# A new layout and order of the first attention stage, and earlier threshold steps in the second stage, of a three-stage kernel

### What is the reference?

```python
x = x + attention_0(layernorm(x), ctx)      # stage 1: 16 query heads of 128, 4 key/value heads, rmsnorm of q and k
x = x + ffn_0(layernorm(x))                 # stage 2: 2048 hidden values, the top 204 of each row are kept
x = x + attention_1(layernorm(x), ctx)      # stage 3: 16 heads of 32
x = x + mix_1(layernorm(x))

# attention_0
q = (h @ Wq + bq).reshape(b, s, 16, 128).transpose(0, 2, 1, 3)
k = (ctx @ Wk + bk).reshape(b, se, 4, 128).transpose(0, 2, 1, 3)
v = (ctx @ Wv + bv).reshape(b, se, 4, 128).transpose(0, 2, 1, 3)
k, v = repeat(k, 4), repeat(v, 4)
q, k = rmsnorm(q) * qn_w, rmsnorm(k) * kn_w
p = softmax(q @ k.T / sqrt(128) + mask)
out = (p @ v) @ Wo

# ffn_0
z = x_flat @ ternary(W_syn).T + b_syn
thresh = top_k(z, 204)[:, -1:]
hidden = where(z >= thresh, relu(z), 0)
out = layernorm(x + hidden @ ternary(W_out).T + b_out) * gamma + beta
```

### Which lines change?

In the first stage:

- The 400 score rows of a key head and a batch (4 heads x 100) are taken as three tiles of 128 rows. The last 16 rows of each of the four key heads are taken together, 32 rows each, in one more tile per batch (`R`, `TR`). There are three score banks and four probability tiles, all of 128 rows.
- The sums of squares of four heads go into strips of 32 partitions of one bank (`ss`); one square root and one reciprocal serve four heads; four matmuls of 32 rows spread them to 128 partitions (`bc`). VectorE multiplies the queries by them; ScalarE writes them with the weight applied. GpSimd no longer scales queries.
- The output product is computed once per group, transposed, 128 output columns at a time over 400 rows (`oT`), and turned back by transposes (`o`).
- One buffer of four sets holds the query weight and the output weight in turn, 1 MB per set, loaded again in each group.
- The projected context has two buffers, key and value projections are split into halves (`Ka`, `Va`) that are placed between other work, and the order is new on every engine.

In the second stage the first threshold and the first two steps of tile t+1 are computed within the extraction of tile t, so four counts instead of six remain in the tile's own part; the last step is changed by at most DAMP, and the check of the count allows one more or less by a wider band. The third stage is not changed.

```diff
 def order_a(part):
...
-    for h in range(NH):
-        todo.append(("qss", h))
-        if h + 2 < NH:
-            todo.append(("q", h + 2))
+    for h in range(2, NH):
+        todo.append(("q", h))
+        if h % 4 == 0:
+            todo.append(("ss", h // 4 - 1))
+        if h > 4 and h % 4 == 2:
+            todo.append(("bc", h // 4 - 1))
...
+        else:
+            todo += S_(0, 0) + [("T", j - 1, KV - 1, 2)] + S_(0, 1, 2) + [("V", j, 1)] + only(ahead, ("cT", n, 0), ("cT", n, 1))
+            todo += [("PV", j - 1, KV - 1), ("R", j)] + only(ahead, ("cT", n, 2), ("cT", n, 3)) + [("Va", j, 2)] + T_(0, 0, 1)
+            todo += [("V", j, 2)] + T_(0, 2) + [("TR", j, 1)]
+            todo += S_(1, 0, 1, 2) + [("PV", j, 0)] + only(ahead, ("Ka", n, 0)) + T_(1, 0, 1) + only(ahead, ("K", n, 0), ("Ka", n, 1)) + T_(1, 2)
+            todo += S_(2, 0, 1, 2) + [("PV", j, 1)] + only(ahead, ("K", n, 1)) + T_(2, 0, 1) + only(ahead, ("Ka", n, 2), ("K", n, 2)) + T_(2, 2)
+        todo += S_(3, 0, 1, 2) + [("PV", j, 2)] + only(ahead, ("Va", n, 0)) + T_(3, 0, 1) + only(ahead, ("V", n, 0), ("kT", n, 0), ("kT", n, 1))
+        todo += only(ahead, ("Va", n, 1), ("kT", n, 2), ("kT", n, 3)) + only(ahead and last, ("V", n, 1))
+    todo += [("T", GB - 1, KV - 1, 2), ("oTa", 0)]
...
+    todo += [("oT", 0), ("oT", 1), ("o", 0), ("oT", 2), ("o", 1), ("oT", 3), ("o", 2)]
...
@@ the loads
+            def load_queries(n):
+                sp.dma_start(wq_set(n), Wq[:, n * D:(n + 1) * D].rearrange("(c p) n -> p c n", p=P)).then_inc(w_ld[n], 16)
+
+            def load_out(n):
+                sp.dma_start(wo_set(n), Wo[:, n * P:(n + 1) * P].rearrange("(h p) n -> p h n", p=P)).then_inc(w_ld[n], 16)
...
+                    if j == 0:
+                        for n in range(4):
+                            sp.wait_ge(pj_full, pjn.at(part, g, ("q", 4 * n + 3)) + 1)
+                            load_out(n)
...
+                if part == 1:
+                    for n in range(4):
+                        sp.wait_ge(pj_full, pjn.at(part, g, ("oT", n)) + 1)
+                        load_queries(n)
...
@@ VectorE, the query norms
-                        nc.vector.reciprocal(rs[:, (h - 1) % 2, :], rs[:, (h - 1) % 2, :]).then_inc(qr_set, 1)
...
+                    for a in halves:
+                        nc.vector.reciprocal(rs[:, a * GT // 2:(a + 1) * GT // 2], rs[:, a * GT // 2:(a + 1) * GT // 2]).then_inc(rs_set, 1)
...
+                    for r in range(4):
+                        at = qo_head(4 * n + r)
+                        nc.vector.tensor_tensor(at, rs_bank[r][:, 0:GT].rearrange("p (j s) -> p j s", j=GB), at, ALU.mult).then_inc(q_set, 1)
...
@@ TensorE
-                    nc.tensor.matmul(ssb[:, 0:GT], ones[:], sq[:, h % 2, :], start=True, stop=True).then_inc(ss_full, 1)
...
+                    for r in range(4):
+                        last = nc.tensor.matmul(tb[n % 2][r * LEFT:(r + 1) * LEFT, 0:GT], ones[:, 0:LEFT], sq[:, r, :], start=True, stop=True)
...
+                    for r in range(4):
+                        at = slice(r * LEFT, (r + 1) * LEFT)
+                        last = nc.tensor.matmul(rs_bank[r][:, 0:GT], rows32[at, :], rs[at, :], start=True, stop=True)
...
-                    nc.tensor.matmul(sc[r % 2][0:S, 0:E], qo[:, h, j * S:(j + 1) * S], kn[:, j % 2, i, :], start=True,
-                                     stop=True).then_inc(s_full, 1)
...
+                    nc.tensor.matmul(sc[t][:, 0:E], qo_rows(j, slice(i * HPK * S + t * P, i * HPK * S + (t + 1) * P)), kn[:, j % 2, i, :], start=True,
+                                     stop=True).then_inc(s_full, 1)
...
+                    for i in range(KV):
+                        end = (i + 1) * HPK * S
+                        last = nc.tensor.matmul(pj_bank(part, u)[i * LEFT:(i + 1) * LEFT, 0:E], qo_rows(j, slice(end - LEFT, end)), kn[:, j % 2, i, :],
+                                                start=True, stop=True)
...
-                        last = nc.tensor.matmul(av[0:S, :], qo[:, h, j * S:(j + 1) * S], wo[:, h, :], start=h == 0,
...
+                        last = nc.tensor.matmul(pj_bank(part, ("oT", c))[:, 0:GT], wo_set(c)[:, h, :], qo_head(h), start=h == 0,
...
@@ the second stage, VectorE
+                if e == EVALS - 2:
+                    link(nc.vector.tensor_scalar(near[:], off[:], -DAMP[e], DAMP[e], ALU.max, ALU.min))
+                    link(nc.vector.scalar_tensor_tensor(off[:], off[:], 1.0, near[:], ALU.mult, ALU.subtract))
...
+                if more_z:
+                    first_try(t + 1)
                 link(nc.vector.scalar_tensor_tensor(below[:], z[k], cut[:], z[k], ALU.is_lt, ALU.mult), wait=False)
+                if more_z:
+                    next_try(t + 1, 0)
...
                 nc.vector.tensor_scalar(cut[:], thr[:], 0.0, None, ALU.max).then_inc(flag_set, 1)
+                if more_z:
+                    next_try(t + 1, 1)
...
-                nc.vector.tensor_scalar(bad[:], vsum[:], float(2 * TOPK - 1 - N), None, ALU.not_equal).then_inc(bad_set, 1)
+                nc.vector.tensor_scalar(bad[:, 0:1], vsum[:], float(2 * TOPK - 2 - N), None, ALU.is_lt).then_inc(bad_set, 1)
+                nc.vector.tensor_scalar(bad[:, 1:2], vsum[:], float(2 * TOPK - N), None, ALU.is_gt).then_inc(bad_set, 1)
```

More of the change, by code:

```diff
@@ L308, in _ @@
                 evict_keys(0, 0, 0, i)
-            evict_x(0, 0)
-            act.wait_ge(q_in, 16 * Q_LOADS)
+            for j in (0, 2):
+                evict_x(0, 0, j)
+            act.wait_ge(qw_set, 2)
             for h in range(2):
-                square_query(0, 0, h, pj[h])
+                evict_query(0, 0, h)
+                square_query(0, 0, h)
             def body(part, g):
[L315 to L322, removed]
+                for h in range(2, NH):
+                    evict_query(part, g, h)
+                    if h % 4 == 0:
+                        query_root(part, g, h // 4 - 1)
+                    square_query(part, g, h)
                 for j in range(GB):
@@ new lines, in context, with squares @@
+                    def context(c):
+                        if ahead:
+                            evict_one(part, g, j + 1, c)
+                    def squares(e):
+                        if ahead:
+                            square_key(n, e)
+                    if j == 0:
+                        query_root(part, g, 3)
+                        exponent(0, 0)
+                        exponent(0, 1)
+                        context(0)
+                        exponent(0, 2)
+                        context(2)
+                        evict_probs(part, g, j, 0, 0)
+                        evict_probs(part, g, j, 0, 2)
+                        exponent_left()
+                        squares(0)
+                    else:
+                        evict_probs(part, g, j - 1, KV - 1, 2)
+                        exponent(0, 0)
+                        exponent(0, 1)
+                        exponent(0, 2)
+                        context(0)
+                        exponent_left()
+                        context(2)
+                        evict_probs(part, g, j, 0, 0)
+                        evict_probs(part, g, j, 0, 2)
@@ new lines, in body @@
+                    for t in range(TILES_A):
+                        exponent(1, t)
+                    evict_probs(part, g, j, 1, 0)
+                    if j:
+                        squares(0)
+                    evict_probs(part, g, j, 1, 2)
+                    for t in range(TILES_A):
+                        exponent(2, t)
+                    squares(1)
+                    evict_probs(part, g, j, 2, 0)
+                    evict_probs(part, g, j, 2, 2)
+                    squares(2)
@@ L360, in body @@
+                    if ahead:
+                        key_root(n)
                     if part == 1 and j == GB - 2:
                         ln_root(g + 2)
+                    for t in range(TILES_A):
+                        exponent(3, t)
+                    evict_probs(part, g, j, 3, 0)
+                    if ahead:
+                        evict_keys(part, g, j + 1, 0)
+                        evict_keys(part, g, j + 1, 2)
                 evict_probs(part, g, GB - 1, KV - 1, 2)
                 if part == 1:
-                    evict_x(1, g)
+                    evict_x(1, g, 0)
@@ L399, in layer_norm, with norm_apply @@
                 dve.wait_ge(rstd_set, n)
-                for j in range(GB):
+            def norm_apply(*batches):
+                for j in batches:
                     nc.vector.tensor_scalar(xn[:, j, :], x_in[:, j, :], mv[:, j, 0:1], rstd[:, j:j + 1],
@@ L452, in _ @@
             key_inverse(0)
-            for e in range(EN):
+            for e in range(2):
                 evict_value(0, 0, 0, e, 0)
@@ new lines, in evict_out, with add_out @@
+                def evict_out(c):
+                    key = ("oT", c)
+                    dve.wait_ge(pj_full, pjn.at(part, g, key) + 1)
```

(139 more changed lines are left out.)

512 lines of the change are left out of this document (248 added, 264 removed).

### Where does the old version spend its time?

One profiled execution on the slowest core, in us unless ns is written; L12 is line 12 of the kernel. 1 busy time (PEld: TensorE's weight loads), 2 busy tenths in 40 slices (PEclk: granted clock), 3 DMA queues, 4 the chain that ended last, 5 costly groups with the idle time before them and its releaser, 6 DMA issues. The chain is left out here.

```text
span 4753.0 us, 64430 instructions
## 1 busy us (share of the span) xinstructions
PE 4372.9 (92%) x19386; PEld 2359.9 (50%) x19386; DVE 2836.4 (60%) x6599; ACT 1947.6 (41%) x4308; POOL 493.0 (10%) x412
## 2 busy tenths in 40 slices
PE   7999999999999999999999488888599999999998
PEld 4544445444455445444545244444355555555555
DVE  6446447445464464474454478888556666666665
ACT  2333333323333333333233466666245555555554
POOL 1001001001010010010010112121220000000000
PEclk9999999999999999999999699999799999999999
DMA  3000000000000000000000200000321111111110
GB/s 123 17 20 11 27 13 9 27 20 17 17 14 17 20 11 27 11 10 27 20 10 6 99 23 32 27 33 24 109 68 33 33 33 33 33 33 33 33 33 9
DMA packets 73137, 141.85 MB, mean 30 GB/s; under 512 B 7449, under 2 KB 10749, under 8 KB 71764
## 3 DMA queue, kind: packets, MB, share of 16 engines
q1 hardware_dynamic: 72916, 139.19, 9.5%
HBM read 119.51 MB, written 19.66 MB: 29 GB/s over the span
## 5 line engine op out<-in xcount | busy, mean ns | idle before, releaser
L329 ACT ACTIVATE a_p<-a_p,a_low 100x361 f32<-100x361 f32 x512 | 302.0, 590 | 574.6 <-DVE a_low L491 574.2
L660 PE MATMUL a_av<-a_wo,a_qo 128*100 128x512 f32 x1024 | 446.7, 594 | 2.4 <-DVE a_qo L474 1.3
L588 PE MATMUL a_pj<-a_xT,a_wq 128*128 128x400 f32 x1024 | 371.5, 508 | 20.8 <-DVE a_qo L466 20.0
L633 PE MATMUL a_sc<-a_kn,a_qo 128*100 128x361 f32 x1024 | 366.2, 481 | 22.1 <-DVE a_low L491 22.1
L887 ACT ACTIVATE b_sgn<-b_w_raw,b_nt 128x2048 bf16<-128x2048 f32 x150 | 300.0, 2000 | 183.0 <-DVE b_nt L1002 136.4
L606 PE MATMUL a_pj<-a_wk,a_cT 128*121 128x512 f32 x768 | 353.8, 604 | 18.3 <-ACT a_cT L260 11.4
L1201 PE MATMUL b_o<-b_w_out,b_hT 128*128 128x512 f32 x800 | 352.3, 598 | 18.9 <-DVE b_y L1071 18.9
L1924 PE MATMUL c_pj<-c_wvT,c_cT 128*121 128x512 f32 x768 | 352.2, 594 | 0.0
L284 ACT COPY a_pT<-a_tb 121x300 f32<-121x300 f32 x256 | 101.8, 398 | 603.6 <-PE a_tb L641 603.6
L622 PE MATMUL a_pj<-a_wv,a_cT 128*121 128x512 f32 x768 | 346.2, 594 | 0.0
L1921 PE MATMUL c_pj<-c_cT,c_wkT 128*128 128x361 f32 x1024 | 343.4, 473 | 0.0
(11 more groups left out here) (240 smaller groups left out, 6998.9 us busy)
## 6 DMA issues: line engine op xcount, KB each, us to landing
a_c_in<-in_ctx_dram SPq DMA_DIRECT2D x32, 484.0 KB
c_c_in<-in_ctx_dram SPq DMA_DIRECT2D x32, 484.0 KB
c_f_in<-in_L_ffn_factors_dram SPq DMA_DIRECT2D x8, 1024.0 KB, 5.6
a_c_in<-in_ctx_dram SPq DMA_DIRECT2D x32, 238.0 KB
c_c_in<-in_ctx_dram SPq DMA_DIRECT2D x32, 238.0 KB
a_x_in<-in_x_dram SPq DMA_DIRECT2D x8, 800.0 KB
a_x_res<-in_x_dram SPq DMA_DIRECT2D x32, 200.0 KB
x<-a_x_res SPq DMA_DIRECT2D x32, 200.0 KB
```

What stands on the lines that cost most here:

```text
L329: nc.scalar.activation(p[:, r, 0:E], p[:, r, 0:E], ACT.Exp, bias=low[:, r:r + 1], scale=-1.0, accum_out=tot[:, r:r + 1]).then_inc(exp_set, 1)
L588: last = nc.tensor.matmul(pj_bank(part, u)[:, 0:GT], wq[:, c, h * HD:(h + 1) * HD], xT[:, c, :], start=c == 0, stop=c == DC - 1)
L633: nc.tensor.matmul(sc[r % 2][0:S, 0:E], qo[:, h, j * S:(j + 1) * S], kn[:, j % 2, i, :], start=True, stop=True).then_inc(s_full, 1)
L660: last = nc.tensor.matmul(av[0:S, :], qo[:, h, j * S:(j + 1) * S], wo[:, h, :], start=h == 0, stop=h == NH - 1)
```

### How fast was the old version?

| what | value |
|---|---|
| median of three runs | 4763.23 us |
| the profiled execution's own time | 4755.19 us |
| its span | 4753.0 us |
| mean granted TensorE clock | 0.97 of full |
| busy TensorE, VectorE, ScalarE, GpSimd | 92%, 60%, 41%, 10% of the span |
| first stage, roughly | 0 to 2620 us |
| second stage, roughly | 2620 to 3340 us |
| third stage, roughly | 3340 to 4753 us |

### What was predicted before the run?

The prediction took TensorE to bound the first stage (busy 2303 of 2460 us). Work 190, gaps 60 and second stage 25 us sum to 275 us, so 4763 - 275 = 4488 us, range 4395 to 4590.

### Did it help?

The kernel now needs 5.5% less time.

The changed kernel takes 4500.7 us (4497.49 to 4502.53, six runs), the kernel before 4762.32 us (4754.54 to 4763.54, six runs). The ratio is 0.9452, with a 95% interval of 0.944 to 0.9465. The profiled execution spans 4500.7 us where it spanned 4753.0 us, 252.3 us less; the medians differ by 261.6 us, so some 9 us of the gain lie outside what the two traces show.

What follows compares the result with a forecast made beforehand.

Steps and rivals of the forecast that it cites:

- The work, term by term: First stage, TensorE's own work: four savings, 230 us in all, counted as 190 us.
- The output product: First stage: 1024 instructions over 400 columns instead of 512 give back about 97 us, less 19 us of new transposes: 78 saved.
- The scores: First stage: 1024 to 768 instructions saves 92 us, less 28 us for 256 left-over tiles on strips: 64 saved.
- The sums of squares and their spreading: First stage: sums of squares, 107.8 us, become 512 strip instructions of 400 columns, 62 us: 46 saved.
- The transposes of the probabilities: First stage: transposes fall from 1536 to 1248 instructions, at 0.145 us each: 42 us saved.
- The discount for overlap: First stage: as neighbouring groups overlap, only 190 of the 230 us of saved work are counted.
- The gaps: First stage: TensorE's waits before context transposes (62 us) and scores (22 us) mostly go; 60 us net.
- split chains and new waits: First stage, behind the softmax: they give back some of the removed gaps, leaving 60 us net.
- the way to a slower kernel: First stage: softmax no longer finishes behind fillers; 128 steps wait 2.5 us more, 320 us, about 4810 us; slower 0.03.
- The second stage: Two of six counts leave a tile's chain; TensorE leaves some 2 us a tile to win: 25 us over 25 tiles.
- The weights' reloading: First stage: 8 MB a group, hidden behind some 300 us of work.

### Why was the prediction right in sum, and which of its steps missed?

The measured 4500.7 us lies 12.7 us above the forecast 4488 us and well within the range. The main cause is the one that was forecast: the first stage is bound by TensorE, and the change takes 222 us of TensorE's busy time away, of a stage gain of 239 us; some 197 of the 222 us are work. Two runs show that such work goes straight to the time. With the output product of the old kernel cut from 512 to 400 columns alone, the first stage ended 98 us earlier. With the strips of the new kernel put back on the full array, it ended 162 us later. The merging of the scores and of the transposes was not undone alone; that its part reaches the time is concluded from these two. VectorE's relief is not the main cause: with its reciprocals in the old kernel cut from 338 to 60 us the stage ended only 17 us earlier.

- **The work, term by term.** The output product was put at 78 us less and gave 77.5 (446.7 to 350.0 + 19.2). The scores were put at 64 and gave 79 (366.2 to 261.3 + 26.1). The sums of squares and their spreading were put at 46 and gave 49 (107.8 to 28.1 + 30.3). The transposes of the probabilities were put at 42 and gave 30 (222.4 to 192.2): each now takes 0.154 us, not the 0.145 of the narrower ones. The sum is 236 against 230.
- **The discount for overlap was about right.** The prediction counted 190 of the 230 us because neighbouring groups overlap. The time in which TensorE is busy with anything fell by 222 us, of which an estimated 25 us are clock (see the clock term below); the 197 us that are left stand against the 190.
- **The gaps were the step that missed.** The prediction said that second context buffers and three score banks would remove the waits, 60 us net. The old waits did go, 62.5 us ahead of the context's transposes and 22.1 us ahead of the scores. But the waits of the probabilities' transposes for VectorE's normalising grew from 14.5 to 120.6 us, so TensorE's idle time fell only from 184 to 167 us, 17 us. The prediction named split chains and new waits as a loss and put it at some 24 us, where these waits alone cost 106; it also named this chain as the way to a slower kernel. The new order has fewer fillers between the scores and the transposes of the same key head. VectorE's own order has a part in it, as far as the trace shows: in the last group it stands idle for 1.3 us and then copies a result of TensorE before it normalises. No run tried the other order.
- **A clock term was missing.** TensorE is busy for 80.8 us at the low clock of 1.2 GHz in the old first stage and for 31.3 us in the new one; at the full clock that work would take half, so the clock gave an estimated 25 us that the prediction did not have. In the new kernel all seven low spells follow one gap of 4.5 us a group. Moving the statistics away from that gap left 1.6 us as the longest wait of the softmax, none of the seven spells, and 35 us less (4465.5 us in all), of which some 14 us are clock. The Trainium skill, page "TensorE: Matmul & The Clock Gate", section "Part 1: The HAM clock gate", says that the gate passes half or all of the clock by how busy TensorE has been; that pair of kernels agrees. In the old kernel it is less simple: leaving its layer norms out removed its seven gaps of 6.2 us and the low spells there, but others appeared, five of them behind transposes with no wait above 0.34 us, and TensorE's busy time fell by only 2 us. How much of the old kernel's clock cost its gaps cause stays open.
- **The second stage** was put at 25 us and gave 19 to 25: with the old second stage put back the new kernel took 4525.3 us. The prediction's reason was that TensorE's own work leaves only some 2 us of a tile's 26 us; over 25 tiles that is 50 us, and it counted half of it without saying why. The trace shows some 0.8 us a tile, from 26.24 to 25.4 or 25.5 us, and 17.8 us from the first tile to the last. They come from TensorE's idle time: its wait for VectorE's normalised rows fell from 40.1 to 22.1 us, while its busy time stayed (609 and 611 us).
- **The weights' reloading**, 8 MB a group, was said to be hidden. No wait for it shows among TensorE's waits of the first stage, and a load of 1 MB lands in 5.2 to 5.6 us.

So the gaps gave 43 us too little, and the clock, which was not in the forecast, gave 25 us that made up for more than half of it. That the sum came so near is in part luck; the term for the work, the largest, is not.

### What carries over to other kernels?

Where one engine is busy for over nine tenths of a stage, count its instructions by columns and by how much of the array they use, and allow for the overlap of neighbouring groups: here terms that add up to 236 us were worth 197 us. Price the waits of a new order one by one: after the last scores of a softmax, add up VectorE's and ScalarE's steps, in the order in which they are written, and compare them with TensorE's filler. A long gap of TensorE can cost twice, once as idle time and once through the clock behind it (22 and 14 us for seven gaps of 4.5 us), so work that VectorE can do at any time belongs away from a short chain. But read the clock's cost from TensorE's busy time at the low clock: in the old kernel the removal of seven gaps of 6.2 us gave back 38 us of idle time and only 2 us of busy time.

### What did the runs show of the hardware?

- Four float32 matmuls on strips of 32 rows or columns run side by side. The sums of squares take 0.110 us per instruction on strips and 0.359 us on the full array (28.1 and 92.0 us for 256), the left-over scores 0.102 and 0.325 us (26.1 and 83.1 us): 3.2 to 3.3 times. The Trainium skill, page "TensorEngine Tiling (Array Packing)", section "Theoretical Speedup", gives up to 4 times for a dimension of 32 or less; the runs stay somewhat below it.
- A transpose of a float32 tile costs nearly the same for 100 rows (0.145 us) as for 128 (0.154 us; 0.150 us in the run with late statistics, which has hardly any low clock), so fewer, fuller tiles pay.
- A reciprocal of 400 columns on VectorE is 4.6 times as long as a copy of 400 columns (2.65 us against 0.57 us); 50 columns take 0.47 us.
- The granted clock can fall without a long gap: in the old kernel without its layer norms it fell in five places behind runs of transposes that held no wait above 0.34 us, and a product with the values then took 3.67 us instead of 2.18 us.
